# Five typed products masked together and added by one reduction

**Profiler page.** The page is one execution under the profiler, slowest core; times in us unless marked ns, Lnnn a source line. Parts: engine busy times, 40 slices in busy tenths (PEclk is TensorE's granted clock), DMA queues, the critical chain, the costliest instruction groups (busy, mean ns, idle before and its releaser), DMA issues.

```text
span 3358.4 us, 34012 instructions
## 1 busy us (share of the span) xinstructions
PE 1492.0 (44%) x10077; PEld 1178.0 (35%) x10109; DVE 2185.3 (65%) x4867; ACT 692.7 (21%) x1482; POOL 1707.1 (51%) x1798
## 2 busy tenths in 40 slices
PE   2677666766565525499979550000000000000892
PEld 1466666665555524268854330000000000000342
DVE  2499989965666638779960176767667676766204
ACT  1344333343343313135520010000000000000001
POOL 0577777777777650000000237777777777773002
PEclk7777777777777757665569885555555555555996
DMA  3656665555555520024455313333333333331541
GB/s 92 203 185 192 191 190 189 184 183 185 183 186 185 163 68 1 0 60 118 112 169 210 106 45 96 108 108 108 108 118 108 108 108 108 111 115 54 209 178 43
DMA packets 232237, 435.64 MB, mean 130 GB/s; under 512 B 61143, under 2 KB 159318, under 8 KB 229670
## 3 DMA queue, kind: packets, MB, share of 16 engines
q1 hardware_dynamic: 160688, 260.78, 21.9%
q0 software_dynamic: 70144, 171.26, 19.7%
q10 hardware_dynamic: 1270, 1.80, 0.2%
HBM read 271.17 MB, written 162.52 MB: 129 GB/s over the span
## 4 chain that ended last, share of the span: by engine, by line
PE 37%; POOL 21%; DVE 18%; issue 17%; DMA 4%; SPq 2%; ACT 1%; DVEq 0%; POOLq 0%; ACTq 0%
POOL zone L686 18%; PE ps L1146 9%; PE ps L967 8%; PE ps L1028 8%; PE ps L1130 5%; DVE zone L1695 2%; DMA zone<-h_d,zone 2%; DVE zone L1451 2%; PE ps L979 2%; POOL zone L673 1%; PE ps L1119 1%; DVE zone L1448 1%; DVE zone L1801 1%; PE ps L992 1%; DVE zone L1696 1%
## 5 line engine op out<-in xcount | busy, mean ns | idle before, releaser
L648 POOL DMA_INDIRECT zone<-kv_d,T_ends x830 | 788.8, 950 | 364.4 <-issue 246.5
L686 POOL DMA_INDIRECT zone<-h_d,zone x806 | 763.9, 948 | 246.5 <-issue 239.8
L673 POOL DMA_INDIRECT zone<-sums_d,last_sum_i x50 | 48.5, 970 | 823.2 <-DMA sums_d<-hn 808.6
L1175 PE MATMUL ps<-ident,zone 128*4 128x128 f32 x1 | 0.4, 375 | 1032.4 <-DVE zone L1818 1032.4
L967 PE MATMUL ps<-R,zone 128*128 x1664 | 299.9, 355 | 209.4 <-issue 190.6
L1175 PEld LDWEIGHTS ps<-ident,zone 128*4 128x4 f32 x1 | 0.1, 83 | 1032.6 <-DVE zone L1818 1032.6
L967 PEld LDWEIGHTS ps<-R,zone 128*128 128x128 f32 x1664 | 280.9, 263 | 221.1 <-issue 221.1
L1146 PE MATMUL ps<-zone 128*128 128x512 bf16 (+1 forms) x1472 | 303.8, 365 | 95.6 <-DVE zone L1709 94.2
L1028 PE MATMUL ps<-zone 128*128 128x136 f32 x1664 | 281.7, 329 | 47.6 <-issue 43.6
L1028 PEld LDWEIGHTS ps<-zone 128*128 128x128 f32 x1664 | 254.9, 229 | 75.1 <-issue 60.9
L1130 PE MATMUL ps<-zone 128*128 128x50 bf16 x2368 | 254.2, 281 | 17.4 <-DVE zone L1696 15.3
(11 more groups left out here) (428 smaller groups left out, 2588.5 us busy)
## 6 DMA issues: line engine op xcount, KB each, us to landing
zone<-adj_d SPq DMA_DIRECT2D x18, 3200.0 KB, 10.7
parts_d<-zone SPq DMA_DIRECT2D x104, 544.0 KB, 3.7
state_att<-zone SPq DMA_DIRECT2D x62, 884.0 KB, 3.9
adj_d<-zone SPq DMA_DIRECT2D x18, 1600.0 KB, 7.7
zone<-labels_d SPq DMA_DIRECT2D x52, 512.0 KB, 6.4
zone<-kv_d,T_ends POOLq DMA_INDIRECT x830
zone<-h_d,zone POOLq DMA_INDIRECT x806, 2.5
kv_d<-zone SPq DMA_DIRECT2D x25, 128.0 KB, 1.7
```

Of the source, the lines that this page charges most:

```text
L648: nc.gpsimd.indirect_dma_start(out=ring_slots[:, h % RING, at, :], out_offset=None, in_=kv_d, in_offset=bass.IndirectOffsetOnAxis(ap=edge_ ...
L686: nc.gpsimd.indirect_dma_start(out=gathered[b][:, j * w:(j + 1) * w], out_offset=None, in_=table, in_offset=bass.IndirectOffsetOnAxis(ap=i ...
```

**Timings so far.**

- time, median of 3 runs: 3353.82 us (3353.12 to 3355.72)
- profiled execution: its own time, its span: 3360.15 us, 3358.4 us
- busy share of the span: PE, DVE, ACT, POOL: 44%, 65%, 21%, 51%
- chain that ended last: PE, POOL, DVE, issue: 37%, 21%, 18%, 17%
- typed layer, first and last instruction of VectorE's chain: 1954.1 to 2005.4 us
- GpSimd in the typed layer: 24.2 us busy, 50.8 us idle waiting for VectorE's last link
- gathers from `h_d`, issue to landing: 2.5 us (median)

**Task.**

```
def typed_linear(x, types, W):
    out = jnp.zeros((x.shape[0], W.shape[2]), dtype=x.dtype)
    for t in range(W.shape[0]):
        out = out + jnp.where((types == t)[:, None], x @ W[t], jnp.zeros((), x.dtype))
    return out
...
feat = typed_linear(x, ntype, W_typed)          # 128 columns a node
h_l = typed_linear(h_flat, ntype_rep, al_w)...   # 4 more: attention score as a source
h_r = typed_linear(h_flat, ntype_rep, ar_w)...   # 4 more: attention score as a target
...
out = agg... + x @ W_res + b_res                 # residual product
```

**Modification.** The three types of the first bank are masked by one VectorE instruction, the two of the second bank by two ScalarE instructions, into a buffer of five blocks of 136 columns (two such buffers, in space of the shared zone that is free then). One VectorE reduction adds the five blocks into the output tile. The buffer `hx` of the chain is dropped.

```diff
+        part = Zone(zone, 24000)
+        of_type = [part.take([NTYPE, HXW]) for b in range(2)]
...
-        hx = sb("hx", [128, HXW])
...
             def residual(t, b):
                 act.wait_ge(TS["typed"]["first"], t + 1)
-                nc.scalar.copy(R[:, t, :], product_in[b][2][:, 0:D]).then_inc(TS["typed"]["second"], 1)
+                nc.scalar.copy(R[:, t, :], product_in[b][2][:, 0:D])
+                wait(act, TS["typed"]["result"], t - 1)
+                for k in range(3, NTYPE):
+                    last = nc.scalar.activation(of_type[b][:, k, :], product_in[b][1][:, (k - 3) * HXW:(k - 2) * HXW], ACT.Identity, scale=type_mask[:, t, k:k + 1])
+                last.then_inc(TS["typed"]["second"], 1)
...
                 S, b = TS["typed"], t % 2
-                wait(dve, S["result"], t)
                 dve.wait_ge(S["first"], t + 1)
-                for k in range(NTYPE):
-                    bank, at = (product_in[b][0], k * HXW) if k < 3 else (product_in[b][1], (k - 3) * HXW)
-                    mask = type_mask[:, t, k:k + 1]
-                    if k == NTYPE - 1:
-                        wait(dve, S[f"written{b}"], (t - b) * 16)
-                        wait(dve, hr_scattered[b], (t - b) * 8)
-                        v.scalar_tensor_tensor(hx2[b][:, :], bank[:, at:at + HXW], mask, hx[:, :], ALU.mult, ALU.add).then_inc(S["result"], 1)
-                    elif k == 0:
-                        told(v.tensor_scalar(hx[:, :], bank[:, at:at + HXW], mask, None, ALU.mult), S["chain"], t * (NTYPE - 1) + 1)
-                    else:
-                        told(v.scalar_tensor_tensor(hx[:, :], bank[:, at:at + HXW], mask, hx[:, :], ALU.mult, ALU.add), S["chain"], t * (NTYPE - 1) + k + 1)
+                told(v.tensor_tensor(of_type[b][:, 0:3, :], view(product_in[b][0][:, 0:3 * HXW], "p (k f) -> p k f", k=3),
+                                     bc(type_mask[:, t, 0:3].unsqueeze(2), [128, 3, HXW]), ALU.mult), S["masked"], t + 1)
+                dve.wait_ge(S["second"], t + 1)
+                wait(dve, S[f"written{b}"], (t - b) * 16)
+                wait(dve, hr_scattered[b], (t - b) * 8)
+                v.tensor_reduce(hx2[b][:, :], view(of_type[b], "p k f -> p f k"), AX.X, ALU.add).then_inc(S["result"], 1)
```

**Forecast.** VectorE's chain set the pace; afterwards output-tile reuse against the scatter would bound it: issue 0.3, landing 2.5 to 2.8, wait and sum 0.95 us per two tiles. Taking 1.9 us a tile saves some 2 us: 3352 us, range 3347.5 to 3356.

**Outcome.** Change in run time: +0.25%.

The changed kernel takes 3361.06 us (median of 15 runs, 3356.42 to 3369.32); the kernel before takes 3353.17 us beside it (15 runs, 3347.16 to 3361.95). The ratio is 1.0025, 95% interval 1.0017 to 1.0033: slower by about 8 us, where 2 us less had been forecast.

The account below looks back on a forecast made before the run.

Parts of the forecast that it names:

- VectorE's chain set the pace: Typed layer before the change: five dependent VectorE instructions of 359 ns, 1.80 us of work in a tile's 1.97 us.
- the limit that comes nearer: Output tile's reuse against the scatter of two tiles before: 3.75 to 4.05 us per two tiles, 1.87 to 2.03 each.
- the slow scatters as the way to a slower kernel: Typed layer: every scatter taking 3.9 us would mean 2.55 us a tile and 3368 us; slower had chance 0.04.
- The masks: Typed layer: VectorE's mask over 408 columns some 0.57 us; ScalarE's two masks about 0.37 us each.
- The landing of a scatter: Typed layer, output tile's scatter: 2.5 to 2.8 us to land after 0.3 us to issue; gathers take 2.5 us.
- reach the end whole: Typed layer's saving, some 2 us, reaches the kernel's end whole because the edge loop starts when this stage ends.
- the length of the sum: VectorE's sum over 680 elements in the typed layer: some 0.86 us, on a line through two other reductions.
- 1.9 us a tile: Typed layer's period per tile after the change, against about 1.97 us before; some 2 us off the end.
- the range: Whole kernel's time: 3347.5 to 3356 us around 3352 us; within 0.2% had chance 0.90.
- The slower way: Typed layer with every scatter at 3.9 us: 2.55 us a tile, kernel 3368 us; slower had chance 0.04.

**Why the prediction was wrong.**

**The main cause.** The change makes VectorE write the output tile for longer (a sum of 1.37 us for a last link of 0.36) and so start earlier, while the scatter of two tiles before still reads that tile. Waits for the scatter in the typed layer rose from 1.6 us over 2 tiles to 9.9 us over 11, and VectorE's part of the layer (from its first instruction there to the end of its last) from 51.4 to 59.4 us; the kernel went from 3353.2 to 3361.1 us (ratio 1.0025, 1.0017 to 1.0033). With four output tiles in place of two, and nothing else altered, those waits were gone, the part took 50.5 us, and the time was that of the kernel before (ratio 0.9997, 0.9985 to 1.001). The kernel before, with its chain of five building the sum in the output tile itself from the first link on, and with no other work altered, had 12.5 us of these waits, a part of 61.5 us and a ratio of 1.0029 (1.0013 to 1.0045).

**What was right.** VectorE's chain set the pace, and the output tile's reuse was named as the limit that comes nearer, with the slow scatters as the way to a slower kernel. The masks were sized rightly: 572 ns for 570 on VectorE, 379 for 370 on ScalarE. The landing of a scatter, taken from the gathers at 2.5 us, was 2.5 us in the median. What the layer loses did reach the end whole: 8.0 us of the layer, 7.9 of the time. And without its waits the new way is a little shorter: take from VectorE's part its waits for scatter, products and ScalarE within the layer, and 51.4 - 1.6 - 0.4 = 49.4 us before become 59.4 - 9.9 - 1.3 - 1.3 = 46.9 us after, 1.98 and 1.88 us a tile. That is not less work: VectorE was busy for 44.87 us of its part before and for 46.62 us after. The gaps between the dependent links went.

**First step that failed: the length of the sum.** The forecast gave the sum 0.86 us, off a line through two other reductions of this kernel, 1220 ns for 1024 values and 286 ns for 128, and so VectorE 9 us less work. The second of them is this row of the kernel before:

```profile
L1514 DVE TENSOR_REDUCE Wcat<-hn 128x4 f32<-128x128 f32 x10 | 2.9, 286 | 0.3
```

Both add values that lie side by side. The sum of the change adds values 136 columns (544 bytes) apart, and took 1367 ns; VectorE's work rose by 1.8 us. With the five values laid side by side the same sum over the same 680 values took 861 ns, so the line was right and the layout was not looked at. That kernel had the time of the kernel before (ratio 1.0004, 0.999 to 1.0018) and a part of 51.9 us: 7.5 of the 8.0 us came back with the layout, although the masks became longer. The Trainium skill ("Advanced Engine Details and Errata", section "SBUF Cachelines") states that accesses which stay within a 16-byte line run at full speed and that a new line for each access costs; it gives no size. The trace agrees: here it was 1367 for 861 ns on the read, and 892 for 572 ns when the masks wrote with a stride of 20 bytes in its place.

**Second step that failed: a median where the late ones count.** The forecast named the reuse of an output tile as the limit and put it at 0.3 us to the scatter's issue, 2.5 to 2.8 us to its landing, 0.1 us to the wait's end and 0.86 us for the sum, over two tiles: 1.87 to 2.03 us a tile, and took 1.9 of that. With 1.37 us for the sum the same line gives 2.13 to 2.28 us, 53 to 57 us in all: more than the chain's 51.4, so by this sum the first error alone turns the sign. The rest goes with the spread, which no run tried by itself: the 25 scatters took 2.1 to 4.5 us, the median 2.5. A tile that lands early gives little back, since VectorE's own two instructions take 1.94 us a tile, and one that lands late is paid in full. So the layer came to 59.4 us, 2.38 a tile. One such wait, of 2.29 us, also left TensorE idle for 2.4 us, because TensorE waits for the finished sum before it fills a bank again; its granted clock in 6 us that begin within that idle time was 0.72 where the 45 us behind them had 0.98, and VectorE waited another 1.25 us for products.

With the values side by side and still two output tiles (a sum of 861 ns) the part took 51.9 us, 0.5 us more than the chain, and 7.2 us of waits for the scatter stayed. So 1.9 us a tile would not have been reached with a sum of the forecast length either, though there the masks had become longer.

**Third, the range.** The slower way was priced at 2.55 us a tile if every scatter took 3.9 us, was taken as all or nothing and was given 0.04. The 2.38 us measured lie near that by luck: most scatters were not slow, and the sum was longer. One of the rows at hand already showed a scatter of 3.9 us that held up the chain, whose limit was about 3.6 us from one result to the next write of that tile (2 x 1.97 - 0.36); the change, at the 0.57 + 1.37 us of its two instructions, lowers the limit to 2 x 1.94 - 1.37 = 2.5 us, and POOL's issue and the median landing take 2.8.

**What stays open.** Why some scatters take 4 us and more, and what of the reduction's penalty belongs to the 544 bytes as against any stride, wasn't tried. Nor was it tried to let TensorE fill a bank when the masks are done rather than the sum; the waits for products after the first tile were 1.3 us in all, so this is the smaller part of the 8 us. With four output tiles and the values side by side together the layer took 45.8 us, but the ratio of the time, 0.9989 (0.9975 to 1.0002), does not exclude no change.

**What to carry to other kernels.**

Where an instruction writes into a double buffer that a DMA still reads, count from when it begins to write, not from its end: a longer last instruction shortens the time that the DMA has, even if the engine's work falls. Size that time against the slow transfers of the trace, not the median. And before a reduction's time is taken from another one, compare how their values lie in memory. Where a change moves the last read of a buffer to an earlier instruction, look whether the signal that frees the buffer moved with it.

**What the runs showed of the hardware.**

- A float32 reduction on VectorE of 680 values to 136 took 1367 ns with values 544 bytes apart and 861 ns with values side by side.
- Writing 408 float32 columns out of PSUM with a stride of 20 bytes took 892 ns on VectorE for 572 without it, and 136 columns on ScalarE 497 for 379.
- The scatter of 128 rows of four values, issued by GpSimd, took 2.1 to 4.5 us from issue to landing in one layer, with DMA engines busy for 15% of the time.
